# A Fourier mixer on eight cores: the float16 high part of x written by GpSimd, and all magnitude sums of the next image on ScalarE

### What is the reference?

```python
def reference(x, w1, b1, w2, b2):              # x: (4, 128, 128, 768) float32
    xs = jnp.fft.rfft2(x, axes=(1, 2))         # 128 x 65 modes
    xs = xs.reshape(B, H, Wm, 8, 96)
    xr, xi = jnp.real(xs), jnp.imag(xs)
    o1r = relu(einsum(xr, w1[0]) - einsum(xi, w1[1]) + b1[0])
    o1i = relu(einsum(xi, w1[0]) + einsum(xr, w1[1]) + b1[1])
    o2r = einsum(o1r, w2[0]) - einsum(o1i, w2[1]) + b2[0]
    o2i = einsum(o1i, w2[0]) + einsum(o1r, w2[1]) + b2[1]
    out_c = softshrink(o2r, 0.01) + 1j * softshrink(o2i, 0.01)
    return jnp.fft.irfft2(out_c.reshape(B, H, Wm, C), s=(H, W), axes=(1, 2)) + x
```

### What was edited?

The high part of x is written by GpSimd with a copy (96 x up to 1024 elements, float32 to float16), just ahead of the two subtractions that form the rest, and no longer by ScalarE. GpSimd therefore waits for `combined` instead of for ScalarE. For the first chunk of the next image this stands in GpSimd's order behind `add_odd` of group 21, as the rest did before. All 16 magnitude sums of each next image are taken by ScalarE; VectorE keeps only the last piece of the first image. Nothing else is changed.

```diff
         def on_scalar(n, q):
-            return q < LOADS - 1 if n == 0 else q % 2 == 0
+            return n > 0 or q < LOADS - 1
...
-            def rest_x(n, k):
+            def split_x(n, k):
+                pool.wait_ge(combined, n * NCH + k + 1)
+                if k >= 2:
+
+                    pool.wait_ge(c_done, 2 * (n * NCH + k - 1))
+                m = len(CHUNKS[k])
+                nc.gpsimd.tensor_copy(high[k % 2][0:C, :, 0:m * P],
+                                      xs[k % 2][:, :, 0:m, :].rearrange("c r k m -> c r (k m)")).then_inc(x_high, 1)
                 pool.wait_ge(x_high, n * NCH + k + 1)
-                if k >= 2:
-
-                    pool.wait_ge(c_done, 2 * (n * NCH + k - 1))
                 m = len(CHUNKS[k])
                 for part in range(2):
                     last = nc.gpsimd.tensor_tensor(rest[k % 2][:, part, 0:m * P],
...
-            rest_x(0, 0)
+            split_x(0, 0)
             for n in range(IMAGES):
                 for k in range(-1, NCH):
                     if k + 2 < NCH:
-                        rest_x(n, k + 2)
+                        split_x(n, k + 2)
                 for g in range(GROUPS):
                     add_odd(n, g)
                     if g == GROUPS - 1 - LAG and n + 1 < IMAGES:
-                        rest_x(n + 1, 0)
+                        split_x(n + 1, 0)
...
-            def split_x(n, k):
-                act.wait_ge(combined, n * NCH + k + 1)
-                m = len(CHUNKS[k])
-                nc.scalar.activation(high[k % 2][0:C, :, 0:m * P], xs[k % 2][:, :, 0:m, :].rearrange("c r k m -> c r (k m)"),
-                                     ACT.Copy).then_inc(x_high, 1)
...
             copy_b(0, 0)
-            split_x(0, 0)
             copy_b(0, 1)
...
                     if k >= 1:
                         shrink_above(n, k - 1)
-                    if k + 2 < NCH:
-                        split_x(n, k + 2)
                     if k + 3 < NCH:
                         copy_b(n, k + 3)
...
                 for g in range(GROUPS - LAG, GROUPS):
                     copy_odd(n, g)
-                    if more and g == GROUPS - LAG:
-                        split_x(n + 1, 0)
...
                     if k + 1 < NCH:
                         rest_o(n, k + 1)
-                    for q in pieces_at(k):
-                        if more and not on_scalar(n + 1, q):
-                            sum_x(n + 1, q)
```

More of the change, by code:

```diff
@@ L384, in _ @@
                 nc.gpsimd.memset(where, value).then_inc(set_once, 1)
-            def rest_x(n, k):
-                pool.wait_ge(x_high, n * NCH + k + 1)
+            def split_x(n, k):
+                pool.wait_ge(combined, n * NCH + k + 1)
                 if k >= 2:
                     pool.wait_ge(c_done, 2 * (n * NCH + k - 1))
+                m = len(CHUNKS[k])
+                nc.gpsimd.tensor_copy(high[k % 2][0:C, :, 0:m * P],
+                                      xs[k % 2][:, :, 0:m, :].rearrange("c r k m -> c r (k m)")).then_inc(x_high, 1)
+                pool.wait_ge(x_high, n * NCH + k + 1)
                 m = len(CHUNKS[k])
```

### Where does the old version spend its time?

One profiled execution on the slowest core, in us unless ns is written; L12 is line 12 of the kernel. 1 busy time (PEld: TensorE's weight loads), 2 busy tenths in 40 slices (PEclk: granted clock), 3 DMA queues, 4 the chain that ended last, 5 costly groups with the idle time before them and its releaser, 6 DMA issues.

```text
span 656.9 us, 16486 instructions; the slowest of 8 cores (650.4 to 656.9 us)
## 1 busy us (share of the span) xinstructions
PE 593.8 (90%) x6480; PEld 500.2 (76%) x6480; DVE 547.0 (83%) x1170; ACT 472.4 (72%) x835; POOL 279.3 (43%) x350
## 2 busy tenths in 40 slices
PE   3978999989997999988999799997999899998795
PEld 2976888769986777767989677775998777775694
DVE  1666999979997599987999589998899878998597
ACT  2746898857765688885777588886776768877484
POOL 3004333413557244440447634442154844442198
PEclk9989999989998799998999799999999999999699
DMA  8915450002868453000567835200176600000055
GB/s 244 270 57 145 127 148 15 13 9 67 236 189 263 142 157 111 11 14 8 155 201 239 279 110 158 60 15 13 33 237 183 225 15 14 13 14 15 11 189 188
DMA packets 46646, 75.47 MB, mean 115 GB/s; under 512 B 8453, under 2 KB 16874, under 8 KB 46570
## 3 DMA queue, kind: packets, MB, share of 16 engines
q1 hardware_dynamic: 46560, 74.42, 37.8%
q10 hardware_dynamic: 10, 0.00, 0.0%
HBM read 44.98 MB, written 25.17 MB: 107 GB/s over the span
## 4 chain that ended last, share of the span: by engine, by line
PE 37%; DVE 36%; ACT 16%; issue 8%; POOL 2%; DMA 0%; ACTq 0%; POOLq 0%
PE banks L442 9%; PE banks L531 6%; DVE banks L885 4%; PE banks L492 4%; DVE zt L896 3%; DVE t_rest L874 3%; DVE sums L796 3%; ACT above L661 3%; DVE t_rest L902 3%; ACT zt L666 3%; ACT high L643 3%; PE banks L497 2%; ACT xs L638 2%; DVE yt L849 2%; DVE t_high L902 2%
## 5 line engine op out<-in xcount | busy, mean ns | idle before, releaser
L393 POOL TENSOR_TENSOR rest<-xs,high 96x512 f16<-96x512 f32 (+2 forms) x136 | 148.5, 1113 | 232.6 <-ACT high L643 232.6
L401 POOL TENSOR_TENSOR ring<-ring,above 128x252 f32<-128x252 f32 x72 | 48.4, 673 | 118.9 <-DVE ring L912 118.5
L661 ACT ACTIVATE above<-banks,scaled 128x768 f32<-128x768 f32 (+1 forms) x64 | 57.1, 892 | 39.2 <-PE banks L531 38.7
L885 DVE SCALAR_TENSOR_TENSOR banks<-banks,scaled,above 128x768 f32<-128x768 f32 (+1 forms) x64 | 64.9, 1013 | 20.0 <-ACT above L661 18.7
L531 PE MATMUL banks<-w_t_high,t_high 128*128 128x192 f16 x260 | 65.7, 253 | 14.4 <-issue 12.7
L442 PE MATMUL banks<-fx_scaled,xt 128*128 128x128 f32 x576 | 75.8, 277 | 1.6 <-DVE yt L849 1.6
L542 PE MATMUL banks<-gh_high,zt 128*128 128x128 f16 x384 | 70.9, 222 | 4.6 <-DVE zt L896 4.5
L473 PE MATMUL banks<-fh_high,yt 128*128 128x128 f16 x384 | 70.9, 226 | 2.4 <-DVE xs L864 2.4
L896 DVE SCALAR_TENSOR_TENSOR zt<-zt,banks 128x384 f16<-128x384 f16 x128 | 64.6, 545 | 9.7 <-ACT zt L666 9.7
L442 PEld LDWEIGHTS banks<-fx_scaled,xt 128*128 128x128 f32 x576 | 69.9, 193 | 3.1 <-DVE yt L849 2.5
L643 ACT ACTIVATE high<-xs 96x1024 f16<-96x1024 f32 (+2 forms) x68 | 68.6, 1009 | 4.2 <-DVE xs L864 2.4
(11 more groups left out here) (157 smaller groups left out, 1812.4 us busy)
## 6 DMA issues: line engine op xcount, KB each, us to landing
xt<-x SPq DMA_DIRECT2D x64, 384.0 KB, 4.5
ring<-x SPq DMA_DIRECT2D x72, 256.0 KB, 4.1
out<-ring SPq DMA_DIRECT2D x72, 256.0 KB, 3.0
out<-xt SPq DMA_DIRECT2D x24, 256.0 KB, 2.1
t_high<-t_high SPq DMA_DIRECT2D x124, 32.0 KB, 1.9
zt<-w SPq DMA_DIRECT2D x1, 192.0 KB
t_high<-t_high SPq DMA_DIRECT2D x12, 16.0 KB, 3.6
zt<-w SPq DMA_DIRECT2D x1, 144.0 KB
```

Source lines behind the costliest of these rows:

```text
L393: last = nc.gpsimd.tensor_tensor(rest[k % 2][:, part, 0:m * P], xs[k % 2][:, part, 0:m, :].rearrange("c k m -> c (k m)"), high[k % 2][0:C, ...
L661: nc.scalar.activation(to, d_slots(k)[:, at:at + m, 0:2 * C], ACT.Relu, bias=minus_lam[n % 2]).then_inc(above_ready, 1)
L885: nc.vector.scalar_tensor_tensor(d, d, lam[n % 2], above[:, 0:m, :], ALU.add, ALU.min).then_inc(z_ready, 1)
```

### How fast was the old version?

| | before |
|---|---|
| measured, median of 2 | 659.58 us |
| profiled execution | 658.74 us, span of the slowest core 656.9 us |
| TensorE busy | 593.8 us (90%) |
| VectorE busy | 547.0 us (83%), of it the sums (L796) 25 x 953 ns |
| ScalarE busy | 472.4 us (72%), of it the high part of x (L643) 68.6 us, 68 x 1009 ns |
| one magnitude sum on ScalarE (L613) | 845 ns and 188 ns for reading the accumulator |
| GpSimd busy | 279.3 us (43%), of it the rest of x (L393) 148.5 us, 136 x 1113 ns |
| idle of GpSimd ahead of L393 | 232.6 us, ended by the high part of x |
| granted TensorE clock, slowest core | 0.969 |

### Faster or slower?

Faster: a run takes 1.5% less time than it did.

The changed kernel takes 649.63 us (median of 7 runs, 648.42 to 651.58), against 659.58 us before on the same chip (6 runs): a ratio of 0.9847, 95% interval 0.9827 to 0.9867, or 10 us less. A second comparison, on another chip, gave 649.46 against 659.79 us, ratio 0.9846 (0.9808 to 0.9884). The forecast was 3.6 us less. The slowest core's span went from 656.9 to 647.7 us, the mean of the eight spans from 653.3 to 644.5 us. On the chip of the first four experiments some cores of nearly every execution had a lower granted clock (most often 0.92 to 0.94) and spans some 20 us longer, so the experiments are compared by the mean span of all cores with a granted clock over 0.96.

A forecast was written before the change was run, and what follows sets the result against it. The prediction took TensorE, at 5.18 us a chunk, to bound the second and third image after the change. About 10 us gained and 6 us given back at image starts made about -4 us: 656 us, range 648 to 667.

The forecast's parts named there:

- The floor and the gain in the chunks: Second and third image's chunks: TensorE sets the pace at 5.18 us, at most 0.37 us a chunk gained, 8 to 9 us.
- ScalarE's loop of 4.9 us: Chunks of the second and third image: ScalarE's work with the sum in every chunk comes to about 4.9 us.
- Both pieces on the chain, both worth their length: Second and third image's chunks: high part (0.94 us a chunk) and VectorE's sum (0.95 us every second chunk) leave the chain.
- Tails of the chunk stages, 2 us: Ends of the chunk stages: their shorter tails may add a gain of 2 us.
- The first and the last image: First image's stage B already fills its period on TensorE, the last image is at the floor; both give next to nothing.
- The starts of the images, 5 to 6 us given back: Starts of three images: copies in GpSimd's queue delay stage C of chunk 1 by about 2 us, three times.
- The rival, a copy of over 2.9 us that makes GpSimd the bound: Chunks: GpSimd would exceed TensorE's 5.18 us; at 3.6 us a copy, kernel 685 us; slower by over 2% given 0.08.

The follow-up runs named there:

- the first four experiments: Mean spans: against the changed kernel, sums undone 650.4 us, TensorE's stage B cut 641.4, first two high parts back 643.2; against the kernel before, only sums moved 647.1.

### Why was the prediction right about the limit and wrong about the size?

The forecast was 656 us, 3.6 us less than before, made of about 10 us gained and 6 us given back. The kernel took 649.63 us, 10 us less. The range of 648 to 667 us held it, but the change is nearly three times as large as forecast.

**The main cause** is that VectorE no longer takes the magnitude sums. In the chunks of the second and third image VectorE took one 0.95 us sum in every second chunk, and such a chunk lasted 6.15 us while TensorE needs 5.17 us. With all sums on ScalarE, and nothing else changed, ten chunks took 51.6 instead of 54.6 us. The mean span (of the cores with a granted clock over 0.96) fell by 7.4 us, where the full change gave 10.2 us beside the kernel before on another chip (653.6 to 643.4 us). The high part on GpSimd alone brought ten chunks to 53.1 us and the span down by 4.1 us. Together the two overlap, since the pace can't fall below TensorE's.

**The floor and the gain in the chunks: right.** The forecast said that TensorE's 5.18 us a chunk, read from the last image, would become the limit, worth 8 to 9 us over two images; its own terms, 0.37 us on 26 chunks, make 9.6 us. The chunks went to 5.17 us, and the two images lost 9.2 us. That TensorE is the limit was shown by leaving out a third of its stage B: ten chunks fell from 51.5 to 49.4 us.

**ScalarE's loop of 4.9 us: right.** With TensorE relieved the chunks took 4.94 us.

**Both pieces on the chain, both worth their length: wrong for the high part.** It lay on the chain with 0.94 us a chunk, but taking it away shortened a pair of chunks by 0.39 us only, from about 11.10 to 10.70. VectorE was shrinking z meanwhile, and only 0.41 us of ScalarE's delay reached it. The error did not enter the sum, which was bounded by the floor.

**Tails of the chunk stages, 2 us: right,** at 2.4 us over four images. The first and the last image, forecast at next to nothing, gave another 0.9 us. With the chunks the gain was 12.5 us where about 10 us had been entered, which makes 2.5 us of the miss.

**The starts of the images, 5 to 6 us given back: this is the step that failed.** The forecast had stage C of the second chunk start about 2 us later at each of three starts, because GpSimd's copies stand ahead of its subtractions, and counted that delay in full three times. The copies did make GpSimd later, but only the last start shows a cost of it, 1.0 us: 15.7 to 15.8 us on the cores with a granted clock of 1.00 throughout, against 14.4 to 15.0 us before and with the first two high parts of each image put back on ScalarE.

Two things were wrong. The copies were priced at 1.1 to 2.2 us for a full chunk by the rate of the subtractions; they took 0.61, 0.82 and 1.03 us for 512, 768 and 1024 elements of a partition. The last is 1.0 ns an element, where the two subtractions of the same 1024 elements took 2.27 us, 2.2 ns an element. The Trainium skill ("GPSIMD Engine Reference", section 4.1, Engine selection) says that GpSimd runs operations with one input roughly at line rate, and is about two times slower than VectorE on those with two. The trace agrees that one input is much cheaper than two, by these 1.0 and 2.2 ns; no run here sets GpSimd against VectorE on the same operation. So GpSimd finished the second chunk's rest 1.4 us later by the copies' own time, not 2 us.

The larger error is the overlap. At the second and third image's start stage D of the first chunk waits for a DMA that copies half of its input to other partitions and that SyncE issues behind stores and loads. Stage D began 0.09 us after that DMA's landing on every core, before the change and after it. The landing came 9.2 to 10.4 us after the last even addition, and stage C's end moved from about 7 to 8.4 us, still ahead of it. The DMA swallowed the delay: at the second image's start one core's TensorE waited 3.4 us there before the change and 1.8 us after it, while its wait for GpSimd rose from 0.9 to 3.0 us.

As a whole the three starts took 3.3 us more in the first pair of traces (56.0 against 52.7 us) and 1.6 us more in a second execution of the changed kernel (54.3 us). That is not the price of the copies either: with the sums alone moved and GpSimd's queue untouched they took 54.4 us. Landing and clock differ from execution to execution; at the third image's start TensorE spent 3.8 us at the lower of its two clock levels before the change and 7.7 us after it (mean of eight cores). Putting the first two high parts of each image back on ScalarE moved the mean span by 0.5 us with an error of 0.7 us, so the whole price of the copies there is small. The sum had 6 us for the starts, where the two pairs of traces had 3.3 and 1.6 us: 2.7 to 4.4 us of the miss.

**The rival, a copy of over 2.9 us that makes GpSimd the bound: did not come.** GpSimd needs 1.03 and 2.27 us of the 5.17 us of a chunk.

That the measured time still fell within the range owes more to the range's width than to its centre: both errors, too little gained and too much given back, pointed the same way.

What stays open: how much the starts would gain if that DMA were issued ahead of the loads, which no kernel here tried, what lowers the clock at them, and why the last image stays at 4.93 us a chunk with a relieved TensorE.

### What carries over to other kernels?

A piece on the chain of waits is worth its length only down to the next path beside it: look at what the engine that waits for it was doing meanwhile, and how long it idled just ahead of the handover (here 0.41 us, not 0.94). Where work is dealt out in turn to two engines that hand over to each other in every round, the round with the extra work is the long one on each side; it is better on the engine whose round has a gap anyway, here ScalarE's wait for VectorE and TensorE, even if that engine then has all of it. Before a delay is counted at a start, add the waits of the stalled engine over the next few stages: one that is already long swallows it. Where the trace names nothing for a wait, compare its end with the landings of the DMAs that the stage needs (here 0.09 us apart).

### What did the runs show of the hardware?

- GpSimd converts float32 to float16 as fast as ScalarE: 1.03 us for 96 x 1024 elements, against 1.05 us. With these copies beside the 2.27 us of subtractions in every chunk VectorE's instructions kept their length (shrinkage 1.02 to 1.03 us, the halves of B 0.41 us before and after).
- At the starts of the images cores of one execution differ by up to 5 us (17.5 to 22.8 us at the third image's start in the changed kernel), more than the change at that place. The shortest had TensorE at the lower of its two clock levels for 3.4 us of it, the longest for 13.7 us.
- A small DMA's time to its landing is not fixed: two copies of 16 KB of stage C's output landed 4.4 and 4.8 us after their issue at the second image's start, with stores and loads of 256 and 384 KB in the same queue, and 1.9 and 3.4 us after it at the last image's start, with stores but no loads (kernel before, core 5). Whether the queue or the engines behind it cost the time is not shown.
- TensorE's granted clock can differ in a stretch whose work is the same, from core to core of one execution. From 60 to 135 us, in the first image, it was, in mean, 0.81 on all eight cores of the kernel with a third of stage B left out of the later images, 0.81 on six cores and 1.00 on two of the kernel with only the high part moved, and 1.00 on all eight of the changed kernel. The edits don't touch that stretch's matmuls; what lowers the clock there is not shown.
